# A fused attention and expert layer: order of TensorE's head steps, and where three waits stand

## What was changed

It reorders instructions and waits; what is computed stays the same. On TensorE, the first scores ("s3") of head g+2 are issued in step g ahead of the projection, where they were the first thing of step g+1; the transposes of q for head g+2 move from behind the rank-one scores to ahead of `values(g - 1, 1)`. On ScalarE, the copies of the projections (`take_q`, `take_rest`) go behind the first exponentials and the first `take_weights`, and the copy of q goes ahead. On VectorE, `take_counts`, which empties the bank of the routing counts, goes from near the end of the step to ahead of `low_x`. On GpSimd, `scatter` waits for the landing of the scatter before it instead of its own. The list `USES` follows.

```diff
@@ _step_uses (order of the work banks)
+    if 0 <= g < NG - 2:
+        uses += [("qt", g + 2)]
     for v, r in ((0, R_K0), (1, R_K1)):
...
-        uses += [("xt", t)]
-    if 0 <= g < NG - 2:
-        uses += [("qt", g + 2)]
-    if t is not None:
-        uses += [("pa", t)]
+        uses += [("xt", t), ("pa", t)]
@@ GpSimd
             def scatter(c):
                 idx, val = DSTI[:, c:c + 1], UPD[:, c, :]
+                if c >= 1:
+                    pool.wait_ge(scattered, 16 * c)
...
                     in_=scv[c % 2][:], in_offset=None, compute_op=ALU.add).then_inc(scattered, 16)
-                pool.wait_ge(scattered, 16 * (c + 1))
@@ TensorE, step(g)
-                if ahead:
-                    scores(g + 1, "s3")
                 if behind:
                     values(g - 1, 3)
...
                 if now:
                     weight_rows(g, 0)
+                if 0 <= g < NG - 2:
+                    q_rows(g + 2)
                 if behind:
                     values(g - 1, 1)
...
-                if 0 <= g < NG - 2:
-                    q_rows(g + 2)
                 if now:
                     weight_rows(g, 2)
+                if -1 <= g < NG - 2:
+                    scores(g + 2, "s3")
                 if t is not None:
                     project_q(t)
@@ ScalarE, step(g)
+                if ahead:
+                    exp_scores(g + 1, 3)
+                    exp_scores(g + 1, 2)
+                    exp_rank_one(g + 1, 3)
+                if now:
+                    take_weights(g, 0)
                 t = tile_at(g - 1, R_XT)
                 if t is not None:
                     take_q(t)
...
-                if ahead:
-                    exp_scores(g + 1, 3)
-                    exp_scores(g + 1, 2)
-                    exp_rank_one(g + 1, 3)
-                if now:
-                    take_weights(g, 0)
                 if ahead:
                     exp_scores(g + 1, 1)
                     exp_scores(g + 1, 0)
+                if 0 <= g < NG - 2:
+                    rows(("qt", g + 2), QT[g % 2][:], P)
+                if ahead:
                     exp_rank_one(g + 1, 2)
...
-                if 0 <= g < NG - 2:
-                    rows(("qt", g + 2), QT[g % 2][:], P)
                 if now:
                     take_weights(g, 2)
@@ VectorE, heads_step(g)
-                if behind:
-                    take_values(g - 1)
+                if route_at(g) is not None:
+                    take_counts(b)
                 t = tile_at(g, R_XT)
                 if t is not None:
                     low_x(t)
+                if behind:
+                    take_values(g - 1)
...
-                if route_at(g) is not None:
-                    take_counts(b)
```

## The computation

```python
xn = layernorm(x)                                   # x: 8 x 512 x 512
# attention: 8 query heads, 2 key/value heads, width 64, causal
q, k, v = xn @ Wq, xn @ Wk, xn @ Wv                 # q, k rotated (rope)
out  = softmax(mask(q @ k.T * scale)) @ v
qp, kp = sum(q[..., :3] * dirs), sum(k[..., :3] * dirs)
geo  = softmax(mask(qp[:, None] * kp[None, :])) @ v # rank-one scores
s = (out + head_scales * (geo - out)) @ Wo
# experts: top 2 of 8, each a sparse update of one dense matrix
logits = clip(xn @ gate_w.T, -50, 50)
rw = softmax(top2(logits))
weighted = (softmax(expert_atom_weights) @ atoms) * sigmoid(importance)
vals = sum_k rw[k] * weighted[top_idx[k]]           # 4096 positions mask_idx
g = silu(xn @ W.T + segment_sum(xn[:, cols] * vals, rows))
return x + s * g
```

## The kernel as it stood

| | value |
|---|---|
| median of 3 runs | 1230.66 us (1230.1 to 1234.98) |
| time of the profiled execution | 1232.7 us, its span 1230.7 us |
| TensorE matmuls busy over the span | 1047.0 us (85%) |
| VectorE / ScalarE / GpSimd busy | 799.3 (65%) / 593.0 (48%) / 518.6 us (42%) |
| mean granted TensorE clock | 0.908 of full speed |
| stretch 240 to 340 us (heads), of 100 us | PE 87.4, DVE 64.6, ACT 64.3, POOL 41.8 us, clock 0.91 |
| stretch 540 to 640 us (heads), of 100 us | PE 88.2, DVE 70.1, ACT 66.8, POOL 48.9 us, clock 0.95 |

### Profiler output for the unedited kernel

The page is one execution under the profiler, slowest core; times in us unless marked ns, Lnnn a source line. Parts: engine busy times, 40 slices in busy tenths (PEclk is TensorE's granted clock), DMA queues, the critical chain, the costliest instruction groups (busy, mean ns, idle before and its releaser), DMA issues.

```text
span 1230.7 us, 21363 instructions
## 1 busy us (share of the span) xinstructions
PE 1047.0 (85%) x6536; PEld 885.8 (72%) x6537; DVE 799.3 (65%) x1811; ACT 593.0 (48%) x1691; POOL 518.6 (42%) x611
## 2 busy tenths in 40 slices
PE   2976897898897898898898898884899999988988
PEld 1855676787786787787787677773688888866776
DVE  3573685685685685686685575798644444457888
ACT  2033575576575676676576577654211111112221
POOL 2044263364363463364363353523433333316664
PEclk9567898898898998999898889876899999999999
DMA  9612031112122112122122110443445454549997
GB/s 252 247 75 53 18 36 35 36 32 40 35 33 38 36 31 40 36 34 37 36 32 31 27 19 2 154 121 113 122 165 162 165 163 162 162 143 316 373 348 287
DMA packets 66938, 130.55 MB, mean 106 GB/s; under 512 B 13992, under 2 KB 23368, under 8 KB 65640
## 3 DMA queue, kind: packets, MB, share of 16 engines
q1 hardware_dynamic: 49280, 93.66, 25.4%
q0 software_dynamic: 17584, 35.94, 10.6%
HBM read 76.67 MB, written 52.90 MB: 105 GB/s over the span
## 4 chain that ended last, share of the span: by engine, by line
PE 50%; POOL 13%; DVE 11%; DMA 10%; ACT 8%; issue 8%; SPq 0%; POOLq 0%; DVEq 0%; ACTq 0%
PE O L802 6%; PE sg L974 5%; PE work L677 5%; PE sg L976 5%; PE sg L975 5%; DMA upd_d<-scv,sci 5%; POOL pair_d L619 4%; PE work L694 3%; PE sg L763 3%; PE work L695 3%; PE work L696 3%; PE cb L677 3%; DMA FY<-y_d,FI 3%; POOL KG L578 2%; PE sg L764 2%
## 5 line engine op out<-in xcount | busy, mean ns | idle before, releaser
L1337 DVE TENSOR_REDUCE NM<-sg 128x1 f32<-128x512 f32 (+3 forms) x256 | 118.9, 486 | 132.7 <-PE sg L765 129.1
L1083 ACT ACTIVATE PT<-sg,NM 128x512 f32<-128x512 f32 (+3 forms) x256 | 133.5, 526 | 94.0 <-DVE NM L1337 93.8
L802 PE MATMUL O<-V,CTS 128*128 128x64 f32 x1280 | 177.5, 280 | 0.1
L802 PEld LDWEIGHTS O<-V,CTS 128*128 128x128 f32 x1280 | 166.4, 200 | 0.2 <-ACT CTS L1102 0.2
L1356 DVE SCALAR_TENSOR_TENSOR PT<-GT,RR,PT 128x512 f32<-128x512 f32 (+3 forms) x256 | 153.4, 620 | 2.3
L578 POOL TENSOR_SCALAR KG<-KRX,onehot 24x512 fp32r<-24x512 f32 x64 | 117.5, 1838 | 45.3 <-PE sg L780 41.1
L1094 ACT ACTIVATE GT<-sg,NMG 128x512 f32<-128x512 f32 (+3 forms) x256 | 134.9, 538 | 2.3 <-PE sg L780 1.7
L1207 ACT ACTIVATE XGTH<-work 128x512 fp32r<-128x512 f32 x72 | 43.1, 599 | 190.8 <-PE work L677 190.8
L677 PE MATMUL work<-ident,DP 128*128 128x128 f32 x384 | 70.3, 321 | 71.6 <-POOL DP L546 32.2
L974 PE MATMUL sg<-DPH,XGTH 128*128 x288 | 121.8, 423 | 6.1 <-DVE XGTL L1670 5.7
L1681 DVE TENSOR_SCALAR stage<-sg,GG 128x512 f32<-128x512 f32 x72 | 54.1, 751 | 109.3 <-PE sg L976 56.1
(11 more groups left out here) (230 smaller groups left out, 2579.6 us busy)
## 6 DMA issues: line engine op xcount, KB each, us to landing
y_d<-stage SPq DMA_DIRECT2D x72, 256.0 KB, 2.0
X<-in_L_attn_x SPq DMA_DIRECT2D x32, 256.0 KB
xn_d<-XN SPq DMA_DIRECT2D x32, 256.0 KB, 2.0
upd_d<-CTS SPq DMA_DIRECT2D x8, 1024.0 KB, 10.6
stage<-upd_d SPq DMA_DIRECT2D x16, 512.0 KB, 4.8
FA<-ao_d SPq DMA_DIRECT2D x32, 256.0 KB, 5.3
FX<-in_L_attn_x SPq DMA_DIRECT2D x32, 256.0 KB, 5.2
out<-FO SPq DMA_DIRECT2D x32, 256.0 KB, 4.4
```

Source lines behind the costliest of these rows:

```text
L802: last = pe.matmul(O[:, i, :], CTS[:, g % 2, o:o + P], V[:, n % 3, j, h // REP, :], start=j == 0, stop=j == i)
L1083: act.activation(PT[g % 2][:, OFF[i]:OFF[i] + w], SG[bank][:, at_:at_ + w], ACT.Exp, bias=NM[:, g % 2, i:i + 1], accum_out=LS[:, g % 2, 0, ...
```

## Timing with the edit

Faster: a run takes 3.1% less time than it did.

The changed kernel takes 1194.71 us in the median of four runs, the kernel before 1230.38 us on the same chip: a ratio of 0.969, interval 0.965 to 0.972. It is faster by 3.1%, half of what was forecast, and outside the range. In every ratio here an execution more than 1.5% above the fastest of its kernel is left out, which concerns one execution, of the moved scatter wait alone.

What follows compares the result with a forecast made beforehand. TensorE was taken to set the pace in the head steps. From 1230.7 us, a ceiling of 32 + 29 + 29 = 90 us was subtracted and 18 us of returning waits added: about 1159 us, range 1138 to 1188 us.

Steps and rivals of the forecast that it cites:

- The two stalls go, 61 us: TensorE, head steps: waits for GpSimd's subtraction (32.2 us, six times) and the routing counts' copy (28.7 us, seven times) vanish.
- Behind each stall the clock is at half rate, so 29 us more come back: TensorE after each stall: slow clock loses about 2.2 us of work; thirteen stalls give about 29 us more.
- 18 us come back as new waits: Head steps: VectorE and ScalarE chains, q copy, low part of x and GpSimd's remaining stall return 18 us in all.
- The wait for the copy of q: TensorE: the second k transpose now waits for the q copy sharing its bank; part of the 18 us.
- a chain that would show: VectorE and ScalarE chains (maximum, exponential, combination) show more often in head steps of about 10 us; part of the 18 us.
- The early scores mostly keep these losses low: VectorE takes its first maximum during the projection, which mostly keeps the returning losses low; no separate size.
- The way to a slower kernel: TensorE waits before early scores for ScalarE's exponentials and q copy, 1.5 us in most of 62 steps; 0.03 slower.

## Looking back

### Why the kernel got faster, and by only half of what was forecast

**The main cause.** Two things had to come together. Moving the two waits took away TensorE's stalls, 32.2 us for GpSimd's subtraction and 28.7 us for the copy of the routing counts; the new orders, with the next head's first scores issued early, kept most of what GpSimd then did out of the way of what TensorE waits for. With the moved waits alone the kernel took 1.0035 of the time before, with the new orders alone 0.997, with all but the early scores 1.015, and with everything 0.969. So neither half has a gain of its own; it is in their combination. Figures of a stretch below are for seven batches of heads, from the first to the last copy of the routing counts: 635.4 us before, 601.9 us after.

**What links them.** Once the scatter no longer waits for its landing, GpSimd goes straight on to its subtraction, and that falls on VectorE's combinations of the two softmaxes. With the moved waits alone the first combination of a head, 0.77 us before, took 1.46 us in the mean and 3.1 us where it was hit; TensorE stood 23.8 us in 20 waits for it, and was busy at half clock for 96.7 us where it had been for 73.9 us. With the early scores VectorE's maxima start sooner (it stood 94.6 us for the first scores before and no longer does), the first combination is mostly through before the subtraction (0.82 us), and the second one is hit instead (0.99 us for 0.61 us), for which TensorE stood 0.8 us in all. The test of this link: the moved waits with the old orders, and GpSimd held back until VectorE's combinations were done, took a ratio of 0.968 in place of 1.0035. Of the 39.9 us by which its seven batches were shorter, all but nothing came through the clock: busy time at half rate fell from 96.7 to 16.5 us, which is worth 40.1 us, and idle time only from 65.6 to 59.8 us. The same hold on the changed kernel gained nothing (0.982); there TensorE waited 17.9 us for the rank-one keys made behind it. That the early scores work through the collisions alone is not shown: without them TensorE also stood 22.1 us, not 10.2 us, for the low part of x, which VectorE makes behind the combinations.

The Trainium skill states in "SBUF — State Buffer", section "Who interferes with whom", that a VectorE instruction with two inputs in SBUF contends with a GpSimd instruction that reads SBUF. With that the trace agrees: the combination and the minimum, which have two SBUF inputs, were stretched beside the subtractions, while the maxima of 384 columns, which read PSUM, stayed at 0.55 us before and after. The same section of the Trainium skill says that the order of issue decides who blocks. With that the trace agrees in part only: a combination that is recorded as started behind GpSimd's first subtraction and 0.16 us ahead of its second ended 0.5 us behind the second, so the second went first. And not every read of GpSimd's blocked: with the moved waits and GpSimd held back, seven combinations of 512 columns lay beside GpSimd's multiplication for the rank-one keys alone, and six of them took their usual 0.75 us.

**The forecast, step by step.**

- *The two stalls go, 61 us.* Right: both were gone, but for 0.2 us.
- *Behind each stall the clock is at half rate, so 29 us more come back.* Mis-sized. TensorE was busy at half clock for 73.9 us of seven batches before and 51.8 us after; half of the difference, 11.1 us, is what came back. The step took it that the clock falls only behind the long stalls. After the change no wait of TensorE in these batches exceeds 1.5 us, and the clock still falls 8 times. Six of these begin within 2.2 us of the end of a wait of 1.4 to 1.5 us with the same history: a minimum of VectorE on 32 columns took 2.2 us beside GpSimd's subtraction where it took 0.19 us before, which delayed a maximum, an exponential and so TensorE. In both kernels with GpSimd held back the minimum took 0.19 us, TensorE's waits for these exponentials were at most 0.5 us, and its busy time at half clock was 36.7 us (new orders) and 16.5 us (old ones). The latter is 57.4 us less than before, worth 28.7 us, so this term was to be had, but not by removing the stalls alone. That the half rate comes from these six waits is read from their place in time; no run took this collision away and nothing else.
- *18 us come back as new waits.* Too small. TensorE's idle time fell by 30.7 us only, from 85.0 to 54.3, with 60.9 us of stalls gone: 30 us of other idle time came. The wait for the copy of q, which shares a bank with the transposes (15.4 us), was named in the forecast; that for the copies of the projection, now later (9.0 us), was not; that for the exponentials before scores (8.7 us) was named as a chain that would show, but its cause was the collision on the minimum. A further 8.3 us are in TensorE's busy time: it fell by 2.8 us though the half clock costs 11.1 us less. No experiment took this part up.
- *The early scores mostly keep these losses low.* A helper in the forecast, and on the chip one that the gain hangs on: without them 1.015, with them 0.969. The collisions were not among the forecast's terms at all. It asked what TensorE would find when it no longer waited for GpSimd, and never what a GpSimd that no longer waits would run beside. Nothing in the totals showed it: GpSimd was busy for 42% of the span, VectorE for 65%.
- *The ends.* The forecast had no term for them. Ahead of the seven batches 7.2 us were gained and behind them 5.3 us lost. In the last stretch TensorE's waits for exponentials before scores rose from 3.9 to 14.4 us, but the early scores do not cost this: with them put back it was 14.4 us too. It was 14.5 us with the moved waits undone and 6.4 us with the moved waits alone, so it goes with the rest of the new orders; which of them is open.

The account for the profiled runs: in seven batches idle 30.7 + half clock 11.1 - busy otherwise 8.3 = 33.5 us; with the ends 33.5 + 7.2 - 5.3 = 35.4 us.

**The way to a slower kernel** that the forecast named, TensorE standing before the early scores in most steps for 93 us, did not come: in the seven batches TensorE never stood over 0.15 us before them. The real danger was elsewhere: the moved scatter wait by itself made the kernel 3.0% slower, with the counts copied early as well it was 0.35% slower, and the early copy was not tried alone.

### What to carry to other kernels

When you take a wait away from an engine off the critical path, look in the timeline for what it will run next and which operation of its neighbour then lies beside it; here the vanished wait had, by accident, kept GpSimd off VectorE's combinations. Judge a collision by who waits for the operation that is hit: the moved waits with GpSimd held back were as fast as the full change (0.968 and 0.969) with the most VectorE busy time of those accounted for (472.8 us of seven batches, 422.1 us before), and 41 us of the surplus lay on one product that nobody waits for soon. Weigh a small operation by its place, too: the minimum on 32 columns lost 2 us once a batch, and six of the eight falls of the clock came behind the wait that this led to. And test the parts of a change alone and together, for two parts that are worth nothing or a loss by themselves can be worth 3% as a pair.

### What the runs showed of the hardware

- VectorE operations with both inputs in SBUF stretch several times beside GpSimd's subtractions: 512 columns from 0.75 to 3.1 us, 384 columns from 0.61 to 2.5 us, an operation on 32 columns from 0.19 to 1.9 us in the mean, a product on 640 columns from 0.84 to 2.4 us in the mean. GpSimd's multiplication of 24 x 512, which often follows the subtractions, took between 1.55 and 2.6 us in the changed kernel; a combination that lay beside it alone mostly kept its time (0.75 us in six of seven cases with 512 columns).
- The granted clock of TensorE fell to 1.2 GHz eight times in seven batches of the changed kernel, whose idle time there was 54.3 us and whose longest wait was 1.5 us. It stayed at 0.99 of full rate in the kernel with the moved waits, old orders and GpSimd held back, which had more idle time (59.8 us) and a longest wait of 2.0 us. So neither the sum nor the longest wait tells how much of the time is at half rate. What decides it is not shown here.
